# A mixture-of-experts kernel: the merged 32-row tail step of both shared parts moved from the front to the end

## The edit

The front ends after its 6 full steps (`PRE = T - 1`). The tail step of both parts becomes the last of 7 steps behind the routed loop. By then part two's slot has been given to an expert, so the ring loads one entry more at its end: number `EX`, which is part two's weights again, and the tail's products read part two from that slot. VectorE's schedule of gathered sums gets one step more. The tail tile's sum starts from zero, takes its routed rows and the residual first, and the tail products are added straight from PSUM with the gate as a factor.

```diff
-    PRE = T
+    PRE = T - 1
     POST = SU - PRE
-    FRONT = PRE - T
 
     def shared_step(u):
-        if u == PRE - 1:
+        if u == SU - 1:
             return None, T - 1
-        if u < PRE:
-            return (0, u) if u < FRONT else (1, u - FRONT)
-        return 0, u - PRE + FRONT
+        return (1, u) if u < PRE else (0, u - PRE)
 
-    ADDED = [0, 4, 10, 16, 22, 4 * T]
+    ADDED = [0, 4, 10, 16, 21, 26, 4 * T]
...
+        TAIL_COL = [0, slot_for(EX) * SLOT]
...
             def load_weights(n):
                 slot = slot_for(n)
-                sp.dma_start(arena_a[:, slot * SLOT:slot * SLOT + UPC], w_up[n]).then_inc(s_win[slot], 16)
-                sp.dma_start(arena_a[:, slot * SLOT + UPC:(slot + 1) * SLOT], w_down[n]).then_inc(s_win[slot], 16)
+                of = n if n < EX else SHARED - 1
+                sp.dma_start(arena_a[:, slot * SLOT:slot * SLOT + UPC], w_up[of]).then_inc(s_win[slot], 16)
+                sp.dma_start(arena_a[:, slot * SLOT + UPC:(slot + 1) * SLOT], w_down[of]).then_inc(s_win[slot], 16)
...
-            for n in range(4, EX):
+            for n in range(4, EX + 1):
                 weights_ready(n - 2)
...
-            weights_ready(EX - 2)
             weights_ready(EX - 1)
+            weights_ready(EX)
...
             def transpose_hidden(u, q):
...
-                rows = 2 * CG if isinstance(u, int) and u == PRE - 1 else P
                 for c in range(IC):
-                    last = nc.tensor.transpose(ps[0:IW[c], 5, c * P:c * P + rows],
-                                               h_mul[0:rows, q, c * P:c * P + IW[c]], ident[0:rows, 0:rows])
+                    last = nc.tensor.transpose(ps[0:IW[c], 5, c * P:(c + 1) * P],
+                                               h_mul[:, q, c * P:c * P + IW[c]], ident[:, :])
...
             def up_tails(q, ks):
...
-                                      arena_a[:, part * SLOT + (w * DC + k) * INTER:part * SLOT + (w * DC + k + 1) * INTER],
+                                      arena_a[:, TAIL_COL[part] + (w * DC + k) * INTER:TAIL_COL[part] + (w * DC + k + 1) * INTER],
...
-                if u == PRE - 1:
+                if u == SU - 1:
+                    pe.wait_ge(s_wready, EX + 1)
                     up_tails(q, range(0, DC // 2))
...
-                if isinstance(s, int) and s == 0:
-                    down_tails(u - 1, 1 - b)
-                else:
-                    down(u - 1, col_before, 1 - b)
+                down(u - 1, col_before, 1 - b)
...
             transpose_hidden(pairs * 2 + SU - 1, (SU - 1) % 2)
-            down(pairs * 2 + SU - 1, 0, (SU - 1) % 2)
+            down_tails(pairs * 2 + SU - 1, (SU - 1) % 2)
...
             for u in range(PRE):
                 if u == 0:
+                    link(v.memset(y_sb[0:TAIL, T - 1, :], 0.0))
...
+            for t in range(finished, T - 1):
+                finish(t, pairs * 2 + SU - 1)
             dve.wait_ge(s_comb, T * TOPK)
-            keep_shared(SU - 1, pairs * 2 + SU - 1)
-            for t in range(finished, T):
-                finish(t, pairs * 2 + SU)
+            tail = y_sb[0:TAIL, T - 1, :]
+            link(v.scalar_tensor_tensor(tail, tail, gates[0:TAIL, 1:2], x_sb[0:TAIL, T - 1, :], ALU.mult, ALU.add))
+            dve.wait_ge(s_y, pairs * 2 + SU)
+            for half in range(2):
+                own = y_sb[0:CG, T - 1, half * (D // 2):(half + 1) * (D // 2)]
+                for part in range(SHARED):
+                    last = v.scalar_tensor_tensor(own, ps[(2 * part + half) * CG:(2 * part + half + 1) * CG,
+                                                          6 + (SU - 1) % 2, 0:D // 2], gates[0:CG, 1:2], own,
+                                                  ALU.mult, ALU.add)
+                    if part < SHARED - 1:
+                        link(last)
+                if half == 0:
+                    link(last)
+            last.then_inc(s_store, 1)
```

More of the change, by code:

```diff
@@ L828, in down_tails @@
                             a = (2 * part + half) * CG
-                            w = part * SLOT + UPC + c * D + half * (D // 2)
+                            w = TAIL_COL[part] + UPC + c * D + half * (D // 2)
                             last = mm(ps[a:a + CG, 6 + q, 0:D // 2], h_t[0:IW[c], q, c * P + part * CG:c * P + (part + 1) * CG],
@@ L867, in _ @@
                 part, t = shared_step(u)
-                if u in (0, FRONT):
+                if u == 0:
                     pe.wait_ge(s_wready, part + 1)
-                shared(u, u, t, None if part is None else part * SLOT, shared_step(max(u - 1, 0))[0] * SLOT)
+                shared(u, u, t, part * SLOT, part * SLOT)
             def column(s):
@@ L899, in pair @@
                 s0, s1 = b * 2, b * 2 + 1
-                before = None if first else column(s0 - 1)
+                before = SLOT if first else column(s0 - 1)
                 c0, need0 = column(s0), needed(s0)
@@ L1047, in _, with silu, copy_hidden @@
             nc.scalar.activation(score[:, :, :], logit[:, :, :], ACT.Exp).then_inc(s_sc, 1)
-            def silu(u, q):
+            def silu(u, q, rows=P):
                 act.wait_ge(s_h, u + 1)
-                rows = 2 * CG if isinstance(u, int) and u == PRE - 1 else P
                 nc.scalar.activation(h_act[0:rows, q, 0:INTER], ps[0:rows, 1 + 2 * q, 0:INTER], ACT.Silu
                                      ).then_inc(s_silu, 1)
-            def copy_hidden(u, q):
+            def copy_hidden(u, q, rows=P):
                 act.wait_ge(s_htr, u + 1)
                 for c in range(IC):
-                    last = nc.scalar.copy(h_t[0:IW[c], q, c * P:(c + 1) * P], ps[0:IW[c], 5, c * P:(c + 1) * P])
+                    last = nc.scalar.copy(h_t[0:IW[c], q, c * P:c * P + rows], ps[0:IW[c], 5, c * P:c * P + rows])
                 last.then_inc(s_ht, 1)
@@ L1098, in _ @@
                 copy_hidden(pairs * 2 + u - 1, (u - 1) % 2)
-                silu(pairs * 2 + u, u % 2)
+                silu(pairs * 2 + u, u % 2, P if u < SU - 1 else 2 * CG)
             for q in range(2):
                 act.wait_ge(s_turn[q], pairs * 16 + 16)
-            copy_hidden(pairs * 2 + SU - 1, (SU - 1) % 2)
+            copy_hidden(pairs * 2 + SU - 1, (SU - 1) % 2, 2 * CG)
         @block.vector
@@ L1430, in place_weights, with gate @@
                 v.tensor_scalar(weight_col[:, :], tile_tmp[:, :], float(SLOT), None, ALU.mult).then_inc(s_slots, 1)
-            def gate(u, q):
+            def gate(u, q, tails=False):
                 dve.wait_ge(s_silu, u + 1)
@@ L1436, in gate @@
                     dve.wait_ge(s_htr, u - 1)
-                if isinstance(u, int) and u == PRE - 1:
+                if tails:
                     v.tensor_tensor(h_mul[0:2 * CG, q, 0:INTER], ps[2 * CG:4 * CG, 2 + 2 * q, 0:INTER],
@@ L1447, in keep_shared @@
                 dve.wait_ge(s_y, number + 1)
[L1448 to L1454, removed]
+                if u < PRE:
                     v.tensor_copy(y_sb[:, t, :], ps[:, 6 + u % 2, :]).then_inc(s_ya, 1)
@@ L1528, in _ @@
                 u = PRE + k
-                gate(pairs * 2 + u, u % 2)
+                gate(pairs * 2 + u, u % 2, u == SU - 1)
                 if k == 0:
@@ L1540, in _ @@
                     added += 1
-                    if added == (finished + 1) * TOPK and finished < k + FRONT:
+                    if added == (finished + 1) * TOPK and finished < k:
                         finish(finished, pairs * 2 + u)
                         finished += 1
-                while added >= (finished + 1) * TOPK and finished < k + FRONT:
+                while added >= (finished + 1) * TOPK and finished < k:
                     finish(finished, pairs * 2 + u)
                     finished += 1
+            for t in range(finished, T - 1):
+                finish(t, pairs * 2 + SU - 1)
             dve.wait_ge(s_comb, T * TOPK)
-            keep_shared(SU - 1, pairs * 2 + SU - 1)
-            for t in range(finished, T):
-                finish(t, pairs * 2 + SU)
+            tail = y_sb[0:TAIL, T - 1, :]
[12 more added lines that the diff above has]
+            last.then_inc(s_store, 1)
         @block.gpsimd
```

## The program it belongs to

```python
x = x + tanh(g_xattn[0]) * xattn(layernorm(x), ctx)        # 8 x 100 tokens of 512, 16 heads
x = x + tanh(g_ffn[0]) * ffn(layernorm(x))

def ffn(x):                                                # 800 tokens
    scores = softmax(x @ Wg.T)                             # 16 experts, 4 groups
    topi = top 4 experts of the best 2 groups
    y = sum over topi of score * (silu(x @ W1.T) * (x @ W3.T)) @ W2.T      # inner size 352
    z = silu(x @ Ws1.T) * (x @ Ws3.T) @ Ws2.T              # shared, inner size 704 = two parts of 352
    return y + z
```

## The kernel as it stood

| | us |
|---|---|
| median of 3 runs | 1011.29 |
| lowest, highest | 1008.01, 1015.54 |
| profiled execution, its own time | 1014.15 |
| its span | 1012.1 |
| TensorE matmul busy | 958.3 (95%) |
| VectorE busy | 635.0 (63%) |
| ScalarE busy | 525.7 (52%) |
| GpSimd busy | 456.9 (45%) |

### One profiled run, no edit

How to read it: one execution, slowest core, us unless ns; L and a number is a source line. 1 busy time by engine, 2 the same in 40 slices (tenths; PEclk the granted TensorE clock), 3 DMA queues, 4 the chain that set the end, 5 groups by cost and what they waited for, 6 DMA issues and landing times.

```text
span 1012.1 us, 16420 instructions
## 1 busy us (share of the span) xinstructions
PE 958.3 (95%) x5615; PEld 478.8 (47%) x5616; DVE 635.0 (63%) x1131; ACT 525.7 (52%) x1054; POOL 456.9 (45%) x337
## 2 busy tenths in 40 slices
PE   6999999879999999999999989999999999999996
PEld 3344444323444443444344445655555555555553
DVE  5586676579999999999999947673111111111156
ACT  2432222249999999999999962212223223222210
POOL 2053433316787777777777782011222222222165
PEclk9999999979999999999999999799999999999998
DMA  8962443468878888877886655505777878775265
GB/s 312 233 171 110 139 133 127 142 139 137 150 132 134 142 141 136 140 136 134 135 138 135 102 82 214 212 11 160 202 222 251 264 229 252 268 223 172 70 176 159
DMA packets 299200, 166.16 MB, mean 164 GB/s; under 512 B 276352, under 2 KB 276352, under 8 KB 296832
## 3 DMA queue, kind: packets, MB, share of 16 engines
q1 hardware_dynamic: 253472, 130.96, 54.1%
q0 software_dynamic: 7648, 24.91, 7.7%
q10 hardware_dynamic: 38016, 9.44, 5.0%
HBM read 68.67 MB, written 28.90 MB: 96 GB/s over the span
## 4 chain that ended last, share of the span: by engine, by line
PE 50%; POOL 26%; issue 10%; DVE 7%; DMA 4%; ACT 3%; POOLq 0%; DVEq 0%; SPq 0%; ACTq 0%
POOL arena_a L1629 24%; PE ps L794 20%; PE ps L839 11%; PE ps L621 6%; PE ps L598 6%; DMA q_t<-parts 2%; PE ps L723 2%; PE ps L638 2%; PE ps L806 2%; DVE span_max L1250 1%; ACT arena_a L1003 1%; DMA arena_a<-in_wq 1%; ACT parts L942 1%; PE ps L736 1%; PE ps L580 1%
## 5 line engine op out<-in xcount | busy, mean ns | idle before, releaser
L1250 DVE TENSOR_REDUCE span_max<-ps 128x1 f32<-128x481 f32 (+2 forms) x400 | 351.4, 904 | 20.4 <-PE ps L638 12.4
L1003 ACT ACTIVATE arena_a<-ps,exp_bias,q_step 128x962 uint8<-128x962 f32 (+1 forms) x288 | 330.2, 1157 | 23.2 <-DVE exp_bias L1270 12.4
L1629 POOL CAST arena_a<-arena_a 128x3072 bf16<-128x3072 uint8 x100 | 274.0, 2749 | 123.0 <-DMA arena_a<-arena_a 117.3
L638 PE MATMUL ps<-arena_a,q_t 128*128 128x481 bf16 (+1 forms) x864 | 226.1, 376 | 19.9 <-DVE span_max L1250 7.8
L794 PE MATMUL ps<-arena_a,xt 128*128 x544 | 172.4, 460 | 0.3 <-issue 0.3
L1441 DVE TENSOR_TENSOR proj_d<-ps,proj_f 128x352 f32<-128x352 f32 x46 | 24.1, 524 | 179.2 <-ACT proj_f L1052 179.1
L638 PEld LDWEIGHTS ps<-arena_a,q_t 128*128 128x128 bf16 x864 | 62.7, 98 | 151.0 <-ACT arena_a L1003 69.9
L839 PE MATMUL ps<-arena_a,proj_r 128*128 (+3 forms) x276 | 128.2, 601 | 0.8 <-ACT proj_r L1059 0.8
L794 PEld LDWEIGHTS ps<-arena_a,xt 128*128 128x128 f32 x544 | 100.3, 190 | 60.2 <-issue 16.3
L1059 ACT COPY proj_r<-ps 128x128 f32<-128x128 f32 x141 | 27.9, 270 | 188.4 <-PE ps L806 184.3
L1658 POOL DMA_DIRECT2D expert_out<-xt x34 | 19.7, 580 | 165.1 <-DVE xt L1465 165.1
(11 more groups left out here) (186 smaller groups left out, 899.2 us busy)
## 6 DMA issues: line engine op xcount, KB each, us to landing
arena_a<-in_w_up SPq DMA_DIRECT2D x18, 1408.0 KB, 6.3
arena_a<-in_w_down SPq DMA_DIRECT2D x18, 768.0 KB, 9.1
key_parts<-parts SPq DMA_DIRECT2D x23, 512.0 KB, 2.7
expert_out<-xt POOLq DMA_DIRECT2D x34, 256.0 KB, 2.4
arena_a<-in_ctx_t SPq DMA_DIRECT2D x3, 1536.0 KB, 13.8
expert_out<-xt SPq DMA_DIRECT2D x17, 256.0 KB, 2.9
arena_a<-in_wkv SPq DMA_DIRECT2D x2, 1024.0 KB, 13.0
token_rows<-xt SPq DMA_DIRECT2D x7, 256.0 KB, 13.2
```

The costliest lines, as they stand in the source:

```text
L638: last = mm(ps[:, bank + b, 0:w], q_t[:, head, t * P:(t + 1) * P], k_t[head % NK][:, a:a + w], start=True, stop=True)
L1003: nc.scalar.activation(halves[:, :, a:a + w], ps[:, bank:bank + 2, 0:w], ACT.Exp, bias=exp_bias[:, n % 2:n % 2 + 1], scale=step_of, accum_ ...
L1250: v.tensor_reduce(span_max[:, n % 2, j:j + 1], ps[:, bank:bank + len(blocks), 0:w], AX.XY, ALU.max).then_inc(s_max, 1)
L1629: p.tensor_copy(p_t[n % NPT].rearrange("p c q -> p (c q)").rearrange("p (j i) -> p j i", j=2), pt_u8[n % NT8].rearrange("p (i j) -> p j i" ...
```

## Expected

It took TensorE to bound the kernel where the change acts, except in the last ten microseconds, a chain through gathers, VectorE and a half-filled TensorE. Sum: 1011.3 - 5.0 (front) + 1.5 (end) = 1007.8 us, range 1003.5 to 1012.0.

## Measured

The edit hardly moved the run time (-0.26%).

| | before | after |
|---|---|---|
| median, us | 1012.36 (20 runs) | 1010.45 (20 runs) |
| lowest, highest | 1008.01, 1015.54 | 1006.25, 1013.23 |
| span of the profiled execution | 1012.1 | 1008.9 |
| TensorE matmul busy | 958.3 | 955.2 |
| VectorE busy | 635.0 | 635.7 |

The ratio of the mean times is 0.9974, 95% interval 0.9962 to 0.9987: faster by 2.6 us, 1.3 to 3.8. The medians lie 1.9 us apart.

A forecast was written before the change was run, and what follows sets the result against it.

The forecast's parts named there:

- the term for the end: End of the kernel, behind the routed loop: with the tail step there it grows by about 1.5 us.
- The front gives 5.0 us: End of the front: without the tail step TensorE starts the routed tiles earlier, counted as 5.0 us; everything behind moves too.
- The reload is free: Routed loop: loading 2.1 MB again runs well ahead of its use and costs nothing.
- About half of the tail's products fills a hole: Kernel's end: tail products of 2 x 1.39 plus 1.50 us, about half in TensorE's wait for a gate in VectorE's queue.
- the end grows by 1.5 us along TensorE's chain: Kernel's end: tail's gate near 1005.1, down products near 1008.3, four VectorE operations to 1010.5, against 1009.0 before.
- The store behind is as long: After VectorE's last operation: the final store takes as long as before.
- The way to a slower time: Routed tiles' rows late, only 1.5 us won; slow tail chain behind last gathers adds 5 us: 1014.8; slower: 0.03.

## Afterwards

### Why the prediction was right in its sum and wrong at the end

The kernel became 2.6 us faster (ratio 0.9974, 0.9962 to 0.9987), 1010.45 us against 1012.36 in the medians. The main cause: TensorE is without a gap at the end of the front, so taking the tail step out of it starts all that follows 4.9 us earlier, and at the end the step costs 2.2 us, because there VectorE, not TensorE, is the engine that finishes last. The trace of the changed kernel shows it: VectorE works without a real gap for the last 8.5 us, and the tail's products lie ready a microsecond before it uses them. The prediction was 3.5 us faster than a base of 1011.3, which makes 1007.8; over 20 runs the base stood at 1012.36, about a microsecond higher. The 3.5 us lie inside the measured interval (1.3 to 3.8), but the term for the end was too small and a shorter close, which the prediction did not count, made up for a part of it; that part was luck.

- **The front gives 5.0 us.** Right: 4.9 us in the traces, from the first down product behind the token search to the second routed tile 18.46 us instead of 23.36. With the tail step left out altogether the same stretch took 18.48. The rows of the first routed tile came just in time, as read: TensorE waited 0.25 us.
- **The reload is free.** Right: from the second routed tile to the last-but-one down product of a full tile 295.51 us with it and 295.65 without, at 70.90 MB read instead of 68.67.
- **About half of the tail's products fills a hole, and the end grows by 1.5 us along TensorE's chain.** This step failed. The prediction followed the gate, the products and the four sums, and took TensorE's gap and its slow last product of 4.54 us for lost time. They gave nothing back: with the gate moved ahead in the kernel before, the last product ended 3.0 us earlier and VectorE's end did not move (12.89 us behind the start of the last-but-one down product of a full tile, 12.59 before; all times here count from that start). What sets the end of the kernel before is the landing of the last gather at 9.0 us and 3.5 us of VectorE's work behind it; the slow product was ready only 0.7 us before VectorE came to it. In the changed kernel the last gather lands at 8.7 us, but VectorE, which has more to do, adds it at 11.8. The tail step at the end puts its gate (0.5 us) and four sums (2.0) into VectorE's queue, and VectorE's end moved by 3.3 us, not by 1.5; most of the rest is waiting for gathers, 2.4 us in all instead of 1.9. The last full tile's product ended where it was predicted (8.6 us, 8.5 predicted), but the gate, behind two gathered sums that waited and a finished tile, started at 9.65 us instead of 8.7, and VectorE came to the tail's products a microsecond after they were ready: 15.9 us instead of 14.1. With a half of the tail's up products and two thirds of its down products left out, the stretch from the gate to VectorE's end stayed at 6.25 us; with the tail's gate 2.35 us earlier VectorE's end did not come earlier either (16.1 us), though 0.9 us of that was a new wait for TensorE; with two gathered sums (1.6 us of VectorE) left out, the stretch behind the gate fell by 0.86 us, until VectorE waited for the products.
- **The store behind is as long.** The store is, but the close is not: from VectorE's last operation to the end of the span 2.0 us instead of 3.1. This hid a part of the miss: 3.3 - 1.1 makes the 2.2 us by which the end grew, against 1.5 predicted. The prediction had no reason for it. In the seven traces of this case the kernels that end with a full tile's down product close 3.1 us behind VectorE, and those that end with the tail's in 2.0 to 2.1; the difference is SyncE's closing wait for TensorE's sequencer. Why that wait differs stays open.
- **The way to a slower time.** The rows of the routed tiles did not come late for TensorE. The tail's chain was not the slow one either: its down products took 1.50 us, as in the front.

That 32 rows are no cheaper on VectorE can be read from the traces: a gathered sum of 32 rows takes 0.74 us, one of 128 rows 0.75, and the gate's product 0.53 us on 64 rows and 0.52 on 128. A step that is small for TensorE, 4.3 us of products in the array's column blocks, is not small for VectorE, whose time went here by columns and by operations and not by rows; the four sums of 32x256 took 0.5 us each.

The Trainium skill, page "Perfetto Trace Analysis", section "Optimizing Scalar/DVE Operations", says that each VectorE operation carries an overhead of its own, which depends on the memory it works on, and that grouping into larger operations can help where the engine is saturated. The trace agrees on the overhead: of two operations of one kind that read PSUM, the one of 512 columns took 0.69 us and the one of 352 columns 0.52, where 0.47 would be in proportion. No run here grouped operations.

### What to carry to other kernels

A step moved away from where its engine has no gap gains its whole time there; what it costs in the new place is the work that it puts on the engine that finishes last there, and that can be another one. A gap on TensorE near the end is free room only if TensorE's chain ends last: before counting a gap as lost time, look at when the last transfer lands and at which engine runs without idle time from there to the end. Where the time ahead of the change varies by more than the effect, measure stretches between two events of one trace, not whole times.

### What the hardware showed unexpectedly

The last down product of the kernel before took 4.54 us, and the granted clock from 1000 to 1004 us was 0.72 there, so TensorE spent part of this stretch at the lower of its two levels (1.2 instead of 2.4 GHz). The gaps of 1.09 and 0.76 us ahead of it look like the reason, and are not enough of one. In the run without any tail step, gaps of 1.59 and 0.76 us preceded the same product, and it took 2.85 us at a granted clock of 1.00. From the view by windows, columns start:end, length, then busy us and instructions of PE, PEld, DVE, ACT and POOL, the granted clock, the DMA share and GB/s, first the kernel before, then that run:

```profile
1000.00:1004.00 4.00, 3.01 (x6) 1.27 (x7) 3.67 (x6) 0.59 (x3) 3.07 (x3) 0.72 0.47 150
```

```profile
995.00:1000.00 5.00, 3.39 (x9) 1.36 (x9) 4.65 (x8) 0.59 (x3) 3.17 (x4) 1.00 0.39 130
```

What brought the clock down in the one and not in the other was not settled; it cost nothing, since VectorE came to the product only 0.7 us after it was done.
